# Norm, turns and four split items moved into the end of cross attention; mask tiles turned straight into place

**Profile.** The page is one execution under the profiler, slowest core; times in us unless marked ns, Lnnn a source line. Parts: engine busy times, 40 slices in busy tenths (PEclk is TensorE's granted clock), DMA queues, the critical chain, the costliest instruction groups (busy, mean ns, idle before and its releaser), DMA issues. The chain is left out here.

```text
span 2119.6 us, 28434 instructions
## 1 busy us (share of the span) xinstructions
PE 1744.9 (82%) x9640; PEld 827.9 (39%) x9640; DVE 1396.8 (66%) x2926; ACT 1156.7 (55%) x1596; POOL 776.5 (37%) x518
## 2 busy tenths in 40 slices
PE   6889878885888888888888578999999996099994
PEld 4556622221232223222222344433333324078883
DVE  5233278894989998999998657888898843211113
ACT  2221124884878887888788235656656672022221
POOL 3056142663656665667664251111011000501110
PEclk9999967997999999999999889999999997599997
DMA  5966134457534363324220052111000002135554
GB/s 160 106 232 227 71 119 113 117 138 210 175 104 121 108 186 105 98 79 150 71 71 1 16 159 72 36 36 31 23 27 19 1 1 86 51 115 199 202 168 154
DMA packets 156134, 220.36 MB, mean 104 GB/s; under 512 B 16747, under 2 KB 118516, under 8 KB 156002
## 3 DMA queue, kind: packets, MB, share of 16 engines
q1 hardware_dynamic: 152930, 213.31, 34.4%
q0 software_dynamic: 3072, 5.40, 0.7%
HBM read 167.58 MB, written 53.76 MB: 104 GB/s over the span
## 5 line engine op out<-in xcount | busy, mean ns | idle before, releaser
L825 DVE CUSTOM_DVE_ANT_0 pS<-pS,k_mem 128x800 f32<-128x800 f32 (+1 forms) x512 | 499.8, 1007 | 88.6 <-PE pS L641 65.9
L778 ACT ACTIVATE probsT_mem<-probsT_mem 128x1024 f32<-128x1024 f32 (+1 forms) x416 | 435.8, 1051 | 10.6 <-DVE probsT_mem L848 7.8
L693 PE MATMUL pV<-probsT_mem,v_aug 128*17 128x512 f32 (+4 forms) x2944 | 369.2, 573 | 2.0 <-ACT probsT_mem L778 1.8
L641 PE MATMUL pS<-k_mem,qm_mem 115*128 115x512 bf16 (+2 forms) x1024 | 277.8, 355 | 108.2 <-DVE xnT L825 72.9
L767 ACT ACTIVATE probsT_mem<-pS 128x1024 f32<-128x1024 f32 (+3 forms) x320 | 273.1, 896 | 151.0 <-PE pS L667 80.5
L974 POOL TENSOR_TENSOR probsT_mem<-probsT_mem,x_mem 128x1024 f32<-128x1024 f32 x120 | 283.7, 2364 | 149.9 <-ACT probsT_mem L765 142.6
L765 ACT ACTIVATE probsT_mem<-pM 128x512 f32<-128x512 f32 (+1 forms) x390 | 232.3, 596 | 90.3 <-PE pM L667 77.5
L974 POOL TENSOR_TENSOR probsT_mem<-probsT_mem,xnT 128x1024 f32<-128x1024 f32 (+1 forms) x75 | 177.2, 2362 | 127.1 <-ACT probsT_mem L765 122.1
L641 PEld LDWEIGHTS pS<-k_mem,qm_mem 115*128 115x128 bf16 x1024 | 67.5, 99 | 376.2 <-DVE xnT L825 221.2
L828 DVE TENSOR_REDUCE x_mem<-pT 128x1 f32<-128x512 f32 x253 | 166.1, 682 | 23.2 <-PE pT L641 22.8
L667 PE MATMUL pS<-qm_mem,k_mem 115*128 115x512 bf16 (+3 forms) x640 | 176.7, 349 | 2.6 <-ACT probsT_mem L767 1.1
(11 more groups left out here) (226 smaller groups left out, 2552.5 us busy)
## 6 DMA issues: line engine op xcount, KB each, us to landing
k_mem<-in_L_ffn_fc_w SPq DMA_DIRECT2D x32, 1024.0 KB, 7.7
k_mem<-mask SPq DMA_DIRECT2D x64, 400.5 KB, 3.2
k_mem<-mask SPq DMA_DIRECT2D x64, 400.0 KB, 3.3
k_mem<-in_mask_1x1xSxS_fk SPq DMA_DIRECT2D x16, 800.5 KB, 4.5
mask<-k_mem SPq DMA_DIRECT2D x16, 800.5 KB, 4.0
xnT<-mask SPq DMA_DIRECT2D x48, 256.0 KB, 3.5
mask2T<-causal SPq DMA_DIRECT2D x36, 256.0 KB
qm_mem<-cq_parts SPq DMA_DIRECT2D x112, 64.0 KB, 3.1
```

The lines of the kernel that those rows point to most:

```text
L641: mm = pe.matmul(y_bank(st, k)[:, at:end], st.q[0:CROWS, n % 3, r, tq * P:(tq + 1) * P], st.keys[0:CROWS, GH * g + r, start + at:start + e ...
L693: mm = pe.matmul(pV[r * OW:r * OW + VW, off:QB], v_aug[0:rows, kt, GH * g + r, :], st.probs_of[0:rows, what % 4, r, off:QB], start=kt == 0 ...
L778: act.activation(out, out, ACT.Exp, scale=-1.0).then_inc(st.probs, 1)
L825: dve.tensor_tensor_reduce(scores, scores, mask, 1.0, FAR, ALU.add, ALU.min, out)\
```

**Old kernel.**

- median of 3 runs: 2121.42 us (2118.93 to 2121.65)
- profiled execution, its time: 2121.39 us
- its span: 2119.6 us
- PE busy: 1744.9 us (82%)
- DVE busy: 1396.8 us (66%)
- ACT busy: 1156.7 us (55%)
- POOL busy: 776.5 us (37%)
- HBM read, written: 167.58 MB, 53.76 MB

**Task.**

```python
x = x + _L0_attn_ref(_layernorm(x), Wk, Wq, Wv)
x = x + _L0_xattn_ref(ctx, ctx, _layernorm(x), mask, ...)   # logits + mask * -1e9, softmax, values, @ Wo + bo
x = x + _L0_ffn_ref(_layernorm(x), ...)
...
# inside _L0_ffn_ref
x = layer_norm(hidden_states, ln1_w, ln1_b)
q = (x @ q_w + q_b) / math.sqrt(HEAD)
k = x @ k_w + k_b
v = x @ v_w + v_b
```

**Modification.** Turns of query blocks 1 to 3 no longer pass through DRAM. They come one in each slot, three slots behind the last use of the tile that they replace, and ScalarE copies straight into its place:

```diff
-                if self.masked and slot >= KC and slot % 3 == 1 and (slot - KC) // 3 < KC * (NQB - 1):
-                    return KC + (slot - KC) // 3
+                n, kt = self.chunk(max(slot - 3, 0))
+                if self.masked and slot >= 3 and BLOCKS[n][1] == NG - 1 and BLOCKS[n][0] < NQB - 1:
+                    return KC * (BLOCKS[n][0] + 1) + kt
...
                     if what >= KC:
-                        if what > KC:
-                            act.wait_ge(st.turned_out, 16 * (what - KC))
-                        out = turned_stage
+                        last = st.first[NG * (what // KC) - 1] + kt
+                        act.wait_ge(st.dve_added, last + 1)
+                        act.wait_ge(st.pool_added, last + 1)
```

In cross attention, project is cut into four steps of one tile, in four slots; the norm of a block comes three slots later, that of the third query block after the last slot:

```diff
+                self.pieces_of = [(t, 1) for t in range(TQ)] if self.masked else [(0, 2), (2, 2)]
...
-                for kind, late in (("headsT", 1), ("project", 2), ("norm", 4)):
+                steps = [("headsT", 1, None), ("norm", 7 if self.masked else 4, None)]
+                steps += [("project", 2 + p if self.masked else 2, p) for p in range(len(self.pieces_of))]
+                for kind, late, p in steps:
```

The aggregates and reciprocal roots of the first 8 tiles come in the last block, their norm and turns around the last heads step, and the norm of the third query block behind the last headsT:

```diff
+                if self.masked and slot == self.first[-2] + 1:
+                    yield "early_rstd", None
...
                 yield self.chunks, "values", self.chunks - 1
+                if self.masked:
+                    yield self.chunks, "early_norm", None
+                    for p in range(2):
+                        yield self.chunks, "early_turn", p
                 yield self.chunks, "heads", last
+                if self.masked:
+                    for p in range(2, 4):
+                        yield self.chunks, "early_turn", p
                 yield self.chunks, "headsT", last
-                yield self.chunks, "project", last
+                if self.masked:
+                    yield self.chunks, "norm", last - NG
+                for p in range(len(self.pieces_of)):
+                    yield self.chunks, "project", (last, p)
```

Split items go by columns, so that the first four need only the first turned tiles, and they run ahead of the last norm. `s_rest` moves from `x_mem` to `probsT_mem`:

```diff
-        for kind in ("cq", "fk", "fq"):
+        for kinds in (["cq"], ["fk", "fq"]):
             for c, w in chunks(S):
-                split_items += [(kind, h, c, w) for h in range(2)]
+                split_items += [(kind, h, c, w) for kind in kinds for h in range(2)]
...
             pe.wait_ge(fw_in, 48)
-            pe_turn(pe, 2, 3, xn)
+            for p in range(TQ):
+                wait_freed(pe, B, "project", (len(BLOCKS) - 1, p))
+            pe.wait_ge(xT_ready, 20)
+            pe_split(pe, split_range["f"][:4])
+            pe.wait_ge(part_full, 20)
+            pe_turn(pe, 2, 3, xn, range(4, NT // 2))
             pe.wait_ge(xT_ready, 24)
-            pe_split(pe, split_range["f"])
+            pe_split(pe, split_range["f"][4:])
...
             heads_dve(dve, B)
-            dve_norm(dve, 3, h_sb, xn)
-            dve_turn(dve, 2, "ln1_w", "ln1_b")
-            dve_split(dve, split_range["f"])
+            dve_split(dve, split_range["f"][:2])
+            block_norm(dve, 3)
+            ffn_aggregate(dve, range(8, NT))
+            dve_split(dve, split_range["f"][2:4])
+            ffn_norm(dve, range(8, NT), 2)
+            dve_turn(dve, 2, "ln1_w", "ln1_b", range(4, NT // 2))
+            dve_split(dve, split_range["f"][4:])
...
-            pool_rstd(pool, 3, 2)
-            pool.wait_ge(norms[3].rstd, 1)
+            pool_split(pool, split_range["f"][:2])
+            ffn_rstd(pool, range(8, NT), 2)
+            pool_split(pool, split_range["f"][2:4])
             pool.wait_ge(norms[3].xn, NT)
+            pool.wait_ge(part_last, 20)
             heads_clear(pool, C)
             pool.wait_ge(C.minus_one, 1)
+            pool_split(pool, split_range["f"][4:])
+            pool.wait_ge(part_last, 32)
             queries_clear(pool, C)
             pool.wait_ge(C.shift_clear, 3)
-            pool_split(pool, split_range["f"])
```

More of the change, by code:

```diff
@@ L119, in decoder_program @@
         s_full = x_mem[:, 0, :].rearrange("p (r t) -> p r t", r=SB)
-        s_rest = x_mem[:, 1, :].rearrange("p (r t) -> p r t", r=SB)
+        s_rest = probsT_mem[:, 0:SB * BANK].rearrange("p (r t) -> p r t", r=SB)
         s_parts = probsT_mem[:, 4096:4096 + SB * 3 * BANK // 2].bitcast(BF16)\
@@ L191, in decoder_program @@
         mask2 = nc.dram_tensor("mask2", [S, SC], F32).ap()
-        mask2T = nc.dram_tensor("mask2T", [KC * (NQB - 1), P, QB], F32).ap()
         block = ctx.enter_context(nc.Block())
@@ L308, in pool_rstd, with ffn_rstd, pe_turn @@
             pool.tensor_tensor(rstd[:, :], rstd[:, :], half_neg[:, :], ALU.pow).then_inc(ln.rstd, 1)
-        def pe_turn(pe, n, ln_n, xn):
-            for p in range(NT // 2):
+        def ffn_rstd(pool, tiles, n):
+            ln = norms[3]
+            at = slice(tiles[0], tiles[-1] + 1)
+            pool.wait_ge(ln.aggr, tiles[-1] + 1)
+            pool.wait_ge(norms[2].xn, tiles[-1] + 1)
+            pool.tensor_scalar(rstd[:, at], meanvar[:, at, 1], EPS, None, ALU.add).then_inc(ln.eps, 1)
+            pool.wait_ge(ln.eps, n)
+            pool.tensor_tensor(rstd[:, at], rstd[:, at], half_neg[:, at], ALU.pow).then_inc(ln.rstd, 1)
+        def pe_turn(pe, n, ln_n, xn, pairs=range(NT // 2)):
+            for p in pairs:
                 pe.wait_ge(norms[ln_n].xn, 2 * p + 2)
@@ L322, in pe_turn, with early_turn, ffn_aggregate, ffn_norm @@
                 mm.then_inc(xT_done, 1)
-        def dve_turn(dve, n, weight=None, bias=None):
-            for p in range(NT // 2):
+        def early_turn(dve, p):
+            dve.wait_ge(xT_done, 16 + p + 1)
+            for b in range(2):
+                ins = dve.tensor_scalar(xnT[:, b, p * D:(p + 1) * D], pT[:, p % 2, b * D:(b + 1) * D],
+                                        vec("ln1_w", b), vec("ln1_b", b), ALU.mult, ALU.add)
+            ins.then_inc(xT_ready, 1)
+        def ffn_aggregate(dve, tiles):
+            ln = norms[3]
+            for t in tiles:
+                dve.wait_ge(ln.stat, t + 1)
+                dve.bn_aggr(meanvar[:, t, :], stat6[:, t, :]).then_inc(ln.aggr, 1)
+        def ffn_norm(dve, tiles, n):
+            ln = norms[3]
+            dve.wait_ge(ln.rstd, n)
+            for t in tiles:
+                dve.tensor_scalar(xn[:, t, :], h_sb[:, t, :], meanvar[:, t, 0:1], rstd[:, t:t + 1],
+                                  ALU.subtract, ALU.mult).then_inc(ln.xn, 1)
+        def dve_turn(dve, n, weight=None, bias=None, pairs=range(NT // 2)):
+            for p in pairs:
                 k = NT // 2 * n + p
@@ L394, in __init__ @@
                 self.parts = 2 if causal_keys else 3
+                self.pieces_of = [(t, 1) for t in range(TQ)] if self.masked else [(0, 2), (2, 2)]
                 self.y_num = {"score": 1, "turn": 1, "shifts": GH // self.unit_banks, "heads": 1,
-                              "headsT": 2 // self.unit_banks, "project": 2 // self.unit_banks, "first_pair": 1}
+                              "headsT": 2 // self.unit_banks, "project": 1, "first_pair": 1}
                 self.keys_len = S if causal_keys else SC
@@ L404, in __init__ @@
                 self.y_full = sem(name + "_y_full")
-                self.y_free = [sem(f"{name}_y_free{n}") for n in range(3 if causal_keys else 2)]
+                self.y_free = [sem(f"{name}_y_free{n}") for n in range(3)]
                 self.min_ready = sem(name + "_min_ready")
@@ L416, in __init__ @@
                     self.copied = sem(name + "_copied")
-                    self.turned_out = sem(name + "_turned_out")
-                    self.turned_in = [sem(f"{name}_turned_in{n}") for n in range(2)]
                     self.dve_added = sem(name + "_dve_added")
@@ L520, in steps @@
                     yield "heads", self.finished(slot, at)
-                for kind, late in (("headsT", 1), ("project", 2), ("norm", 4)):
+                steps = [("headsT", 1, None), ("norm", 7 if self.masked else 4, None)]
+                steps += [("project", 2 + p if self.masked else 2, p) for p in range(len(self.pieces_of))]
+                for kind, late, p in steps:
                     n = self.finished(slot, at + late)
                     if n is not None and n % NG == NG - 1:
-                        yield kind, n
+                        if kind != "norm" or self.causal_keys or n // NG < 2:
+                            yield kind, n if p is None else (n, p)
             def program(self):
@@ L598, in wait_item @@
                 eng.wait_ge(st.y_free[k % st.units], k // st.units + 1)
-        turned_stage = causal[:, BANK:3 * BANK].bitcast(F32)
         def mask_here(eng, n, kt):
[L605 to L609, removed]
+            wait_freed(eng, B, "turn", KC * BLOCKS[n][0] + kt)
         def mask_turned(kt):
@@ L671, in heads_pe @@
                     mm.then_inc(st.scores, 1)
+                if kind == "early_turn":
+                    pe.wait_ge(norms[3].xn, 2 * what + 2)
+                    pe.wait_ge(st.dve_added, st.chunks)
```

(66 more changed lines are left out.)

**Estimate beforehand.** One chain was taken to bound the stretch between the stages, and VectorE (90 to 95% busy) cross attention. Terms: -11.6 (chain) - 6 (project) - 2 (DRAM) + 4 (turned slots) = -15.6, so 2106 us; range 2094 to 2117.

**Outcome.** The kernel now needs 0.63% less time.

| | before | after |
|---|---|---|
| median | 2120.77 us (6 runs, 2118.93 to 2123.3) | 2107.01 us (6 runs, 2101.74 to 2112.99) |
| ratio, 95% interval | | 0.9937 [0.9919, 0.9955] |
| profiled execution: time, span | 2121.39, 2119.6 us | 2106.68, 2104.9 us |
| DVE busy | 1396.8 us (66%) | 1403.0 us (67%) |
| HBM read, written | 167.58, 53.76 MB | 157.74, 43.92 MB |

The change saves 0.63%, about 13.4 us of the median before; the interval is 9.5 to 17.2 us.

A forecast was written before the change was run, and what follows sets the result against it.

The forecast's parts named there:

- four early split items: Between cross attention and causal stage: four of 16 items run while TensorE idles, 7.4 us, with 2 us given back.
- Half of the norm and half of the turns: Chain between cross attention and causal stage: 2.6 us of norm and about 3.6 us of turns move into the drain.
- The project in steps: Cross attention, three block ends: single project tiles in four slots save about 2 us each, -6 us.
- The turns in place: Cross attention: 39 slots with a mask turn each cost +4 us; dropping the mask tiles' trip through DRAM saves 2.
- the turned slots: Cross attention: 39 slots with a mask turn each cost about 0.1 us more, +4 us.
- the DRAM way: Cross attention: mask tiles through DRAM hold ScalarE 22.8 us, but VectorE waits 19.5 us there anyway; only about -2 us.
- The way to the other side: Turns hold PSUM units, slots cost +23 us, project saves nothing, drain costs 6 us: about 2131 us; chance of slower 0.06.

**Why the prediction was right in sum, and where it was off.**

The forecast was 2106 us, 15.6 us below the kernel before; measured were 2107.0 us, a saving of 13.4 us (9.5 to 17.2). The main cause is the one named: work moved out of the chain between cross attention and the causal stage. With that part of the change alone the kernel took 2112.29 us, 11.7 us (8.9 to 14.7) below the kernel before; with it alone undone, 2117.89 us, 6.4 us (3.8 to 9.1) below, so on top of the rest it is worth about 7 us. In the traces the stretch from the last value product of cross attention to the first causal matmul shrank from 88.4 to 79.0 us, 9.4 of the 14.7 us by which the spans differ. But the four early split items were forecast at about 5 us net and gave 1, and against that stand gains that the sum did not have or had the other way round, in the norms and in the mask turns. These errors largely cancelled: that the total came within 1 us is in good part luck.

**Half of the norm and half of the turns leave the chain, 6.2 us: right, and it was worth more.** From the start of the norm to the first split item it was 1208.65 - 1196.10 = 12.55 us before; with eight tiles done early and no early split items, 1195.59 - 1189.25 = 6.34 us, so 6.2 us less. Not in the sum was that the third query block's norm and half of the aggregates and roots left the chain too: the norm started 1.6 us sooner for it (19.3 us behind the last value product, not 20.9), and this after the 1 us that the moved work adds to the drain (the end of cross attention, when its last products run out). In that kernel the stretch between the stages was 80.0 us, against 88.4 in the trace before. This is the main cause.

**Four early split items, 4 x 1.84 = 7.4 us, less 2 us given back for the drain and the splits: the step that failed.** With the four items put back behind the turns, and all else of the change kept, the kernel took 2107.3 us (ratio 0.9924 against the changed kernel's 0.9937, within each other's intervals), and the stretch was 80.0 us instead of 79.0. TensorE did stand idle there, and its own work of 6.9 us did leave the long run. But a split item is not TensorE's alone: ScalarE reads it out, VectorE subtracts and rounds, GpSimd makes the third part. VectorE was the engine on the chain, and the run of split items starts 4.4 us later for them: the second norm of eight tiles starts 3.6 us later and takes 0.8 us longer. Another 1.4 us goes behind it. The prediction took the price of a move from the engine that had the room and gave back too little on the engine that had none.

**TensorE's clock in the drain: not in the sum.** In the kernel before, the last project ran at full clock and took 3.72 us in the trace. In the three traced kernels that have the chain as before, with the turns, the project or both changed, it took 5.1 to 6.3 us, and the stretch 90.1 to 92.2 us instead of 88.4. In the kernels with the early turns the project ran at full clock, 3.7 us whole or twice 2.0 us in tiles; in one of them, the part between the stages alone, the clock was lower just before it (0.85 and 0.80 in the two windows of 5 us from 1170 us on). Windows of the kernel with only the project in steps, from 1170 us on; the column of 0.50 and 0.51 is the granted clock:

```profile
1170.00:1175.00 5.00, 3.08 (x13) 2.28 (x12) 0.68 (x2) 1.02 (x1) 0.00 (x0) 0.50 0.00 0
1175.00:1180.00 5.00, 5.00 (x13) 3.92 (x13) 0.85 (x2) 0.00 (x0) 0.00 (x0) 0.51 0.00 0
```

and of the changed kernel:

```profile
1170.00:1175.00 5.00, 3.55 (x28) 2.75 (x26) 4.51 (x11) 1.33 (x2) 0.00 (x0) 1.00 0.00 2
1175.00:1180.00 5.00, 3.96 (x16) 2.88 (x16) 3.60 (x12) 0.19 (x1) 0.00 (x0) 1.00 0.00 0
```

If other executions of the kernel before ran their last project at the lower clock, that would be why the timed gain of the early norm, turns and split items alone, 11.7 us, is above the 9.0 us by which the traced spans differ; no run isolates it.

**The project in steps, 2 us at each of three block ends, 6 us: right in kind, perhaps somewhat too large.** Alone it saved 5.3 us (3.0 to 7.6), which has the 6 us in it. In the traces the three block ends give 3.1 us, or 4.7 us against another trace with the project whole, since at the first of them the wait of 3.00 us came back as four short ones of 1.8 us in sum.

**The turns in place: +4 for the turned slots and -2 for the DRAM way, so +2 us; measured -1.5 us (-3.6 to +0.6) alone.** The 4 us had the right sign and about the right size, the DRAM term was too small. A turn (transpose and copy of one mask tile) costs its slot 0.72 us where it comes in every third and 0.79 us where it comes in each: about 3 us more for the 39 of them. The reason given was wrong, though: the slots that lose their turn are not held by VectorE but get it back in full, 50.4 us for a block with a turn in every third slot, 47.3 us for one with none, and the slots with a turn pay it in full, 55.2 us for a block with ten. That the slots "are held by VectorE and gain little" was a reading of busy shares. That the removed wait of ScalarE, 22.8 us, is mostly covered by VectorE's own wait for the mask rows (19.5 us before, 19.9 after) was right: the stop of VectorE that begins at about 480 us is still there after the change. But ScalarE's ended 2.5 us behind VectorE's, and without it the block with the stop took 6.3 us less on average, of which about 3 are the turns that it no longer has: some 3 us for the DRAM way, 4.4 us in the pair of traces with only the turns changed. How much of it is variation stays open, as the three traces with the DRAM way differ by 2.9 us there.

**The way to the other side** asked for 23 us in the turned slots and nothing from the project. The blocks show about 3 us for the turned slots, and with only the project in steps the kernel was 5.3 us faster; so both are ruled out. Its sum was off, too: with the split items and norms at -13.6 + 6, the turned slots at +23 and the DRAM way at -2 it comes to about 2135 us, not 2131.

**What to carry to other kernels.**

Price a move of work into an idle time on every engine that the work touches, and above all on the one that the chain runs through: four items that took 6.9 us off TensorE's run were worth 1 us, because VectorE, which each of them needs too, was the engine that everything waited for. A pause that all engines share, here the drain of a stage, is where moved work is nearly free: half of a norm and of its turns, 6.2 us, made the drain 1 us longer. And a transfer that goes away, 20 MB of HBM traffic and a wait of 22.8 us here, brings only what sticks out behind another wait: some 3 us.

**What the runs showed of the hardware.**

VectorE's norm of eight 128x256 tiles, the same instructions each time, took 2.67 us with GpSimd idle, 3.50 us where a GpSimd subtraction (1192.62 to 1193.77 us) ran into it, and 4.33 us where GpSimd did three of them from 1187.65 to 1191.55 us, the last 2.2 us of it during the norm; the GpSimd operation took 1.15 us by itself and 1.30 us there. In the norm of 3.50 us the loss sits in one instruction: the first of the eight took 1.24 us, until just behind the end of the subtraction, and the other seven 0.40 us each. The Trainium skill, "SBUF — State Buffer", section "Who interferes with whom", has VectorE, in its two-port modes, and GpSimd share one pair of ports under an exclusive lock: who issues first keeps it for the whole instruction, and the other is blocked. These numbers agree with it, though no run takes GpSimd's work away alone, and that the norm runs in such a mode is not shown.

TensorE's clock fell to 0.50 (the 1.2 GHz level) in the drain of some kernels, where it had been busy for 2.5 to 3.1 us in each 5 us, and stayed at 1.00 (2.4 GHz) in the kernel before with nearly the same work. The Trainium skill, "TensorE: Matmul & The Clock Gate", section "What's actually happening", has these two as the idle and the busy state, and the two levels here agree with it. Why one execution falls and another doesn't stays open here.
